# Causal masks of an attention stage: from mask products on TensorE to factors on GpSimd

## What was changed

The mask table holds 1 and 0 in place of 0 and -1e30. The two mask products behind each pair of scores go; the score product itself closes its accumulation. GpSimd multiplies the 128 columns that the diagonal cuts, in the exponentials of both heads at once, in place, by the mask; the value products wait for all masks of the group. In the last turns of a layer the masks of groups 13 and 14 are interleaved with the layer norm's copies on GpSimd, and those of group 15 stand ahead of its `pool_ln_end`. One semaphore of an early stage is merged with another (`p0_bn` into `p0_dve`), with the counts of its waits changed to suit.

```diff
+def pool_mask(e, m, s, l, w, ic, j):
+
+    g = 16 * l + 4 * w + ic
+    kt = order(w)[j]
+    _, n, o = block(kt)
+    c = o if kt >= 4 else o + n - 128
+    b = g % 2
+    e.wait_ge(s("a_exp"), score_no(g) + 2 * j + 2)
+    a = m.lay[l].at_all[:, 5120 * b:5120 * (b + 1)].rearrange("p (h c) -> p h c", h=2)[:, :, c:c + 128]
+    mask = m.masks[:, 128 * (kt // 4):128 * (kt // 4) + 128].unsqueeze(1).broadcast_to([128, 2, 128])
+    e.e.tensor_tensor(a, a, mask, ALU.mult).then_inc(s("a_msk"), 1)
+
+
+def pool_masks(e, m, s, l, i, j0=0, j1=8):
+    w, ic = divmod(i, 4)
+    for j in range(j0, min(j1, len(order(w)))):
+        pool_mask(e, m, s, l, w, ic, j)
...
@@ pe_scores
-                 m.lay[l].aq[r0:r0 + 64, ic * 512 + tq0:ic * 512 + tq0 + n], start=True, stop=False)
-    for hh in range(2):
-        c = 0 if kt >= 4 else n - 128
-        t.matmul(m.pb[S_BANK + 2 * (j % 2) + hh][:, c:c + 128], m.identb,
-                 m.masks[:, 128 * (kt // 4):128 * (kt // 4) + 128], start=False, stop=True).then_inc(s("a_sm"), 1)
+                 m.lay[l].aq[r0:r0 + 64, ic * 512 + tq0:ic * 512 + tq0 + n], start=True,
+                 stop=True).then_inc(s("a_sm"), 1)
@@ pe_values
-    e.wait_ge(s("a_exp"), score_no(g + 1) - 1 + hh)
+    e.wait_ge(s("a_msk"), mask_no(g + 1))
@@ pool_first
+    pool_masks(e, m, s, l, 12)
     for p in range(3):
         pool_w1(e, m, s, l, p)
-    pool_ln_copy(e, m, s, l, 0)
-    pool_ln_copy(e, m, s, l, 1)
+    for t in range(2):
+        for h in range(4):
+            pool_masks(e, m, s, l, 13 + t, 2 * h, 2 * h + 2)
+            pool_ln_copy(e, m, s, l, t, 2 * h, 2 * h + 2)
+    pool_masks(e, m, s, l, 15)
     pool_ln_end(e, m, s, l, 0)
@@ gpsimd_program
-        for w in range(2, NW):
-            pool_rope(e, m, s, l, w)
+        for i in range(12):
+            if i in (1, 5):
+                pool_rope(e, m, s, l, 2 + i // 4)
+            pool_masks(e, m, s, l, i)
@@ host_consts
-    out["masks"] = np.where(..., 0.0, -1e30).astype(np.float32)
+    out["masks"] = np.where(..., 1.0, 0.0).astype(np.float32)
```

More of the change, by code:

```diff
@@ L202, in __init__ @@
         y.of = [at[:, 4 * 2560 + b * 2048:4 * 2560 + (b + 1) * 2048] for b in range(2)]
+        y.at_all = at
         vt2 = m.b(16 * 192)
@@ L414, in sync_p0, with mean_no @@
     sync_layer_consts(e, m, s)
+def mean_no(j):
+    return 7 * j + 9 if j < NP - 1 else 7 * NP
 def dve_p0_stats(e, m, s, j):
@@ L425, in dve_p0_stats @@
             dve_p0_mean(e, m, s, j - 1)
-        v.bn_stats(parts[:, 6 * i:6 * i + 6], x0(m, 2 * j, 2)[:, 512 * i:512 * i + 512]).then_inc(s("p0_bn"), 1)
-    e.wait_ge(s("p0_bn"), 4 * j + 4)
+        v.bn_stats(parts[:, 6 * i:6 * i + 6], x0(m, 2 * j, 2)[:, 512 * i:512 * i + 512]).then_inc(s("p0_dve"), 1)
+    e.wait_ge(s("p0_dve"), 7 * j + 4)
     for g in range(2):
@@ L440, in act_p0_rs @@
     e.wait_ge(s("consts_v"), CONSTS_V)
-    e.wait_ge(s("p0_dve"), 3 * j + 2)
+    e.wait_ge(s("p0_dve"), 7 * j + 6)
     e.e.activation(rs, mv.rearrange("p (g k) -> p k g", g=2)[:, 1, :], AF.Ln, bias=m.cc[LN_EPS]).then_inc(s("p0_rs"), 1)
@@ L449, in act_p0_norm @@
     _, _, rs, nm = stat0(m, j)
-    e.wait_ge(s("p0_dve"), 3 * j + 3)
+    e.wait_ge(s("p0_dve"), mean_no(j))
     e.wait_ge(s("p0_tr"), 2 * j - 3)
@@ L1358, in score_no, with mask_no @@
     return 224 * l + (8 * i if i < 4 else 32 + 16 * (i - 4))
+def mask_no(g):
+    return score_no(g) // 2
 def f_uses():
@@ L2537, in host_consts @@
     r = np.arange(128)
-    out["masks"] = np.where(np.concatenate([r[None, :] <= r[:, None], r[None, :] >= r[:, None]], axis=1), 0.0, -1e30).astype(np.float32)
+    out["masks"] = np.where(np.concatenate([r[None, :] <= r[:, None], r[None, :] >= r[:, None]], axis=1), 1.0, 0.0).astype(np.float32)
     out["blk"] = (r[:, None] // 64 == r[None, :] // 64).astype(np.float32)
```

## The program it belongs to

```python
def local_attention(q, k, v):            # w windows of 512 queries; keys: own window and the one before
    bk, bv = (look_around(bk), look_around(bv))
    sim = jnp.einsum('bhwid,bhwjd->bhwij', bq, bk)
    mask = (i < j) | (i > j + WINDOW) | (j == -1)
    sim = jnp.where(mask, -jnp.finfo(sim.dtype).max, sim)
    attn = jax.nn.softmax(sim, axis=-1)
    out = jnp.einsum('bhwij,bhwjd->bhwid', attn, bv)
```

## Baseline

| | |
|---|---|
| time, median of 3 runs | 2006.74 us |
| profiled execution, its own time | 2001.2 us |
| its span in the profile (core 1, slowest) | 1999.7 us |
| TensorE busy | 1839.4 us, 92% of the span |
| ScalarE / VectorE / GpSimd busy | 930.8 / 1147.5 / 431.1 us |
| score products, mask products | 448 each |
| GpSimd busy, 1290 to 1350 us (attention, layer 1) | 0.0 us |

### Profiler output for the unedited kernel

The page is one execution under the profiler, slowest core; times in us unless marked ns, Lnnn a source line. Parts: engine busy times, 40 slices in busy tenths (PEclk is TensorE's granted clock), DMA queues, the critical chain, the costliest instruction groups (busy, mean ns, idle before and its releaser), DMA issues.

```text
span 1999.7 us, 31503 instructions; the slowest of 8 cores (1991.0 to 1999.7 us)
## 1 busy us (share of the span) xinstructions
PE 1839.4 (92%) x10112; PEld 829.2 (41%) x10112; DVE 1147.5 (57%) x1729; ACT 930.8 (47%) x1678; POOL 431.1 (22%) x425
## 2 busy tenths in 40 slices
PE   3899999878998999999999898899899999999998
PEld 2244344333444344444444443344344444444443
DVE  6577677566667745666666637666773222232555
ACT  5756566448888532311333325888852112110222
POOL 3232223300003402444444510000430000010000
PEclk9799999989999999999999998999999999999999
DMA  9911111441002053343543271000203212160644
GB/s 228 155 42 62 45 48 56 88 94 22 2 1 32 12 105 69 75 90 68 109 89 81 51 113 22 12 1 2 32 11 53 42 33 43 24 109 5 164 137 158
DMA packets 108766, 129.28 MB, mean 65 GB/s; under 512 B 58848, under 2 KB 76896, under 8 KB 108608
## 3 DMA queue, kind: packets, MB, share of 16 engines
q0 software_dynamic: 31280, 70.53, 20.9%
q1 hardware_dynamic: 76512, 53.60, 9.1%
q10 hardware_dynamic: 816, 3.15, 0.5%
HBM read 155.62 MB, written 29.56 MB: 93 GB/s over the span
## 4 chain that ended last, share of the span: by engine, by line
PE 76%; DVE 6%; ACT 6%; issue 5%; DMA 4%; POOL 3%; ACTq 0%; DVEq 0%; POOLq 0%; SPq 0%
PE ps L2110 29%; PE ps L2304 7%; PE pw L1451 4%; PE ps L2368 4%; PE pw L906 4%; PE pw L2304 4%; PE pw L930 3%; PE pw L1503 3%; PE ps L1484 3%; PE pw L2392 3%; PE pw L1447 2%; DMA arena<-x 2%; PE ps L1489 2%; DMA arena<-wqkv 2%; ACT arena L741 1%
## 5 line engine op out<-in xcount | busy, mean ns | idle before, releaser
L2110 PE MATMUL ps<-arena 128*128 128x512 bf16 x2688 | 597.0, 380 | 2.5 <-DMA arena<-w1p 1.9
L2110 PEld LDWEIGHTS ps<-arena 128*128 128x128 bf16 x2688 | 256.0, 97 | 314.2 <-issue 7.8
L2125 ACT ACTIVATE arena<-ps,arena 128x512 bf16<-128x512 f32 x168 | 115.2, 687 | 427.9 <-PE ps L2110 427.9
L2141 DVE SCALAR_TENSOR_TENSOR arena<-ps,arena 128x512 bf16<-128x512 f32 x168 | 125.7, 748 | 311.3 <-ACT arena L2125 311.3
L1624 ACT ACTIVATE arena<-ps,arena 128x512 bf16<-128x512 f32 (+1 forms) x448 | 203.7, 526 | 6.9 <-PE ps L1489 5.2
L2304 PE MATMUL ps<-arena 128*128 128x512 bf16 x672 | 153.5, 382 | 2.9 <-DVE arena L2139 2.9
L2079 POOL DMA_DIRECT2D arena<-w1p x44 | 24.5, 557 | 552.3 <-PE ps L2110 311.7
L930 PE MATMUL pw<-arena 128*128 128x512 bf16 x512 | 120.8, 388 | 12.9 <-DVE arena L650 11.1
L1451 PE MATMUL pw<-arena 128*128 128x512 bf16 x512 | 126.2, 391 | 3.6 <-ACT arena L2334 1.9
L906 PE MATMUL pw<-arena 128*128 128x512 bf16 x512 | 117.7, 383 | 0.8 <-DVE arena L629 0.8
L1729 DVE TENSOR_TENSOR arena<-arena 32x512 bf16<-32x512 bf16 x256 | 106.6, 417 | 5.1
(11 more groups left out here) (186 smaller groups left out, 2820.8 us busy)
## 6 DMA issues: line engine op xcount, KB each, us to landing
arena<-w1p POOLq DMA_DIRECT2D x42, 512.0 KB, 6.4
arena<-w2p POOLq DMA_DIRECT2D x32, 352.0 KB, 6.8
arena<-x POOLq DMA_DIRECT2D x16, 512.0 KB, 4.5
out<-arena SPq DMA_DIRECT2D x16, 512.0 KB, 2.7
arena<-wqkv POOLq DMA_DIRECT2D x16, 384.0 KB, 16.9
arena<-x SPq DMA_DIRECT2D x5, 1024.0 KB, 12.8
kk_d<-arena SPq DMA_DIRECT2D x32, 128.0 KB, 2.4
rq_d<-arena SPq DMA_DIRECT2D x32, 128.0 KB, 2.6
```

The source lines that it names most:

```text
L2110: i = e.e.matmul(m.pb[2 * (n % 2) + a], y.w1[p % 4][:, k * 256 + a * 128:k * 256 + a * 128 + 128], m.xn_at(k, t * 512, 512), start=(k == 0 ...
L2125: e.e.activation(y.ggb[n % 2], m.pb[2 * (n % 2) + 1], AF.Gelu, bias=y.b1v[:, 2 * p + 1:2 * p + 2]).then_inc(s("g_gg"), 1)
L2141: e.e.scalar_tensor_tensor(y.h4[p][:, t * 512:(t + 1) * 512], m.pb[2 * (n % 2)], y.b1v[:, 2 * p:2 * p + 1], y.ggb[n % 2], ALU.add, ALU.mul ...
```

## Forecast, written ahead of the run

The prediction took TensorE's order of work to bound the attention stages, ScalarE close behind. Gains of 20 and 17.6 us less 12 us lost made 26 us, so 1981 us, range 1962 to 2004 us.

## Timing with the edit

Change in run time: +2.1%.

The kernel with the change took 2052.98 us (2049.66 to 2102.75) against 2005.93 us before. The ratio is 1.0207, 95% interval 1.0165 to 1.0249: slower, and whether by more than 2% is not settled. Between the medians lie 47 us, by the ratio it is about 42, where 26 us of gain were forecast.

The account below looks back on a forecast made before the run.

Parts of the forecast that it names:

- 49 us of TensorE time, nearly all of it on the path: Both attention stages: removing 224 pairs of mask products at 0.22 us each frees 49 us of TensorE, nearly all critical.
- 20 of 32 us: Nine turns per layer with the next window's projections: 144 pairs, 32 us of mask products, of which 20 us is gained.
- ScalarE's idle share: Turns of about 14.4 us: ScalarE idle 8.5 and 7.1 us in 60, leaving at most 1.9 us to gain per turn.
- The 17.6 us from the other turns: Turns outside the nine per layer with projections: removing the other 80 pairs of mask products gains 17.6 us.
- The stall at the copies: Layer norm copies behind masks of groups 13 and 14: TensorE waits 3 us at each of four places, 12 us lost.
- GpSimd's factor was put at 0.7 us: Added GpSimd products of 256 columns: about 0.7 us each, 5.6 us in a turn of 14.4 us, mostly hidden.
- The forecast's slower case: GpSimd's products take some 1.5 us or more beside VectorE, value products wait every turn; about 2030 us.

## Looking back

### Why the prediction was wrong

The forecast was 1981 us (1962 to 2004), a gain of 26 us; the kernel took 2052.98 us, about 47 us more than before by the medians and 42 by the ratio of 1.0207.

Each layer's attention runs in 16 turns, numbered from 0, four for each window of 512 queries. A factor is one of GpSimd's new products with the mask, 256 columns long. The last three full turns (12 to 14) also hold the start of the layer norm: GpSimd copies blocks to bfloat16 for TensorE's mean products, and makes the last step of the norm (the ends), which frees buffers of VectorE.

The main cause of the measured outcome: in the last three turns of each layer the factors were put into GpSimd's queue between the copies and ahead of the ends of the layer norm, and these turns took 58.8 us in place of 38.5 (averaged over cores and layers 58.9 in place of 38.1), which makes about 42 us for the two layers. With the mask products of just the last four groups of turns per layer (12 to 15) back on TensorE, and all other factors still on GpSimd, the kernel took 2006.53 us, ratio to before 1.0007: all of the loss was gone. With the same factors in another order (copies ahead of the factors, ends among them) the three turns took 44.0 us, averaged in the same way, and the kernel 2021.64 us (ratio 1.0112, interval 1.0038 to 1.0186): about 30 of the 42 us were the order. With the ends alone moved, the turns took 54.3 us on core 1 in place of 58.8. In the other order part of the rest has a different cause, read from the trace and not taken apart by a run: GpSimd now ran copies and factors without a gap, and beside such a run one of VectorE's squares of the layer norm, 0.68 us alone, took up to 12.77 us, with the division and TensorE's value products waiting behind it for 8.5 us.

Step by step:

- "49 us of TensorE time, nearly all of it on the path." This step failed, and with it the whole gain. Without any masking, on no engine, the kernel took 1999.9 us, 0.26% or about 5 us less than before (interval 0.11 to 0.41%). The chain of waits before holds only 37 us of mask products, six of the eight pairs in a middle turn. And a place on the chain was no measure of the gain: with the products gone, TensorE waited for what came next.
- The middle turns were to give 20 of 32 us, from ScalarE's idle share. They gave 0.2 us in a turn of 14.4, under 4 us in 14 such turns. (Nine turns per layer were counted at 14.4 us; seven are so long.) The idle share was the wrong measure: ScalarE had 8 us in 60 free, but in single gaps between legs of a loop (scores, exponentials, value products of one head, denominator on ScalarE, division on VectorE, value products of the other head). Taking 0.74 us per turn off ScalarE's activations of the denominators shortened the turn by 0.7 us with the mask products in place (1988.21 us), and by 0.8 us without them (1986.87 us). So the loop through ScalarE and VectorE sets the turn. With the leg shortened and the mask products in place, the chain holds TensorE alone, at 13.7 us per turn: two limits stood 0.7 us apart, and the change moved mainly the lower one. That it must be this leg, and not any work of ScalarE, was not tested.
- The 17.6 us from the other turns: none of it came. The first window's four turns even grew, from 47.5 us to 50.4 (averaged over cores and layers); without masking at all they took 47.8. With the mask products of the last groups alone put back they took 49.8, so this loss belongs to the factors of the first groups. Its mechanism was not isolated. VectorE, whose rotary products are on the chain there, was busy for about 35.2 us of these turns in every run with factors in them, and for 32.1 before the change and without masking; the granted clock was 0.89 after the change, 0.96 before and 0.92 without masking (second layer, averaged over the cores).
- The stall at the copies was named, with the right mechanism, but sized at 3 us for each of four places, 12 us in all. Turns 12 and 13 grew by 7.4 and 5.6 us. In turn 13 the mean products waited 4.0 us for copies, and the late mean products hold up the scores of the next group on TensorE, these hold up exponentials, these the factors, and these the next copies.
- The ends behind the factors of the last group were not seen at all. VectorE's subtraction waited 5.44 us for the first end, and the division behind it kept TensorE waiting 7.8 us. Turn 14 grew by 7.3 us, of which moving the ends gave back 4.5.
- The clock was not in the forecast. In the last three turns TensorE's granted clock was 0.74 in place of 0.96, and it was busy for 35.7 us in place of 30.8, though it had fewer products.
- GpSimd's factor was put at 0.7 us and took 767 ns, and in the middle turns it is hidden: 14.2 us with the factors and 14.2 us with no masking. That step held. The forecast's slower case, factors of 1.5 us in every turn, did not come about; the loss came from another place.

Two of the rows bear on pages of the Trainium skill. GpSimd's factors slowed VectorE where both of its inputs are in SBUF: in the middle turns the rotary products went from 416 to 511 ns and the product of norm and query from 684 to 998 ns, while the division, which reads PSUM, stayed at 688 ns. The Trainium skill, page "SBUF — State Buffer", section "SBUF: two separate sides", says that VectorE and GpSimd share a pair of ports as an exclusive lock, which an operation of VectorE with two inputs in SBUF takes against one of GpSimd that reads SBUF; the trace agrees on which operations are slowed. The slowing cost no time in the middle turns, because VectorE was not what the loop waited for there. It did cost time in the run with the other order: one square, with both inputs in SBUF, took 12.77 us, to the end of 16 copies and 11 factors that GpSimd ran without a gap. And the Trainium skill, page "GPSIMD Engine Reference", section 3.1, gives about 2.6 cycles for each element of a product with two inputs, at 1.2 GHz; an estimate from that is 0.55 us for 256 columns, with the dispatch not counted. The eight factors in that unbroken run took 5.05 us, 0.63 us each.

### What to carry to other kernels

A piece on the chain of waits is an upper bound of what its removal can bring, and the bound can be far off when several in-order engines form a loop: here 49 us of products, 37 of them on the chain, were worth about 5. The cheap test is a run in which the work is left out altogether, before any place is sought for it. And when work moves to an engine that looks idle, go through its queue in the stages where it is not idle: each item put ahead of another makes that one wait for everything the first waits for, and in turns that are a ring of waits a stall comes back larger: copies late by 4.0 us lengthened a turn by 5.6. Closing the gaps in that queue is not free either, where the other engine's operations with two inputs in SBUF have to get in between: here one of them took 12.77 us in place of 0.68.

### What the runs showed that was not expected

- Part of a short product's time on TensorE can come back when it goes. The projection of eight products behind a pair of scores took 1.73 us with mask products ahead of it and 1.84 us without, the value products 1.09 and 1.19 us; with the mask products there (0.22 us for a pair), the first weight load had run beside them. That gives back some 0.3 us of the 1.8 us in a turn.
- An unbroken run on GpSimd can hold up one operation of VectorE until the run is over. Where GpSimd's copies and factors alternated with VectorE's squares, each took about 1.1 us; where GpSimd ran 27 of them without a gap, one square took 12.77 us. What decides between the two was not looked for.
- A stall in one engine's queue came together with a lower clock. In the last three turns the granted clock of TensorE was 0.96 before the change and 0.74 after it, while its busy share went from 30.8 of 38.5 us to 35.7 of 58.9 us. In the same turn eight value products took 1.26 us in one place and, behind a wait of 7.8 us, 2.29 us in another.
